# Second chunks of x, t and the weight product moved 128 bytes modulo 512 in a float32r attention and channel-mix kernel

### What is the reference?

```python
xn = layernorm(x)
k, q, v = (einsum('bsi,oi->bso', xn, W) + b for W, b in ((Wk, bk), (Wq, bq), (Wv, bv)))
scores = einsum('bqd,bkd->bqk', q, k) * 256 ** -0.5      # causal
attn = einsum('bqk,bkd->bqd', softmax(scores), v)
x_prev = concatenate([zeros, xn[:, :-1]], axis=1)
xr = mu_r * xn + (1 - mu_r) * x_prev
xk = mu_k * xn + (1 - mu_k) * x_prev
ffn = sigmoid(xr @ W_r.T) * (square(relu(xk @ W_k.T)) @ W_v.T)
out = x + attn + ffn
```

### Which lines change?

A helper `two_chunks` allocates a tile whose chunk stride is 96 columns (384 bytes) longer than the chunk, followed by a filler of 256 bytes, and returns a view of the columns in use. x, t and m get it, hi and lo each. The second chunk then lies 384 bytes, that is minus 128 modulo 512, from the first; each pair of tile and filler is a multiple of 512 bytes long. The fillers around x_lo (384 and 128 bytes), which had put x_lo minus 128 bytes from x_hi modulo 512, are gone, so x_lo begins at the same place modulo 512 as x_hi. All other tiles keep their places modulo 512, and the instructions and their order are the same.

```diff
+        STEP = 96
+
+        def two_chunks(name, cols):
+            tile = sb(name, [P, NC, cols + STEP], F32R)
+            sb("filler_" + name, [P, 64])
+            return tile[:, :, 0:cols]
+
         sb("filler_a", [P, 40])
-        x_hi = sb("x_hi", [P, NC, S], F32R)
-        sb("filler_xl", [P, 96])
-        x_lo = sb("x_lo", [P, NC, S], F32R)
-        sb("filler_x", [P, 32])
+        x_hi, x_lo = two_chunks("x_hi", S), two_chunks("x_lo", S)
...
-        t_hi, t_lo = sb("t_hi", [P, NC, S], F32R), sb("t_lo", [P, NC, S], F32R)
+        t_hi, t_lo = two_chunks("t_hi", S), two_chunks("t_lo", S)
...
         w_hi, w_lo = {}, {}
-        for names in (("m", "kf"), ("v", "r", "vf")):
+        w_hi["m"], w_lo["m"] = two_chunks("w_hi_m", D), two_chunks("w_lo_m", D)
+        for names in (("kf",), ("v", "r", "vf")):
             w_hi.update({n: sb(f"w_hi_{n}", [P, NC, D], F32R) for n in names})
             w_lo.update({n: sb(f"w_lo_{n}", [P, NC, D], F32R) for n in names})
-            if "m" in names:
+            if "kf" in names:
                 sb("filler_e", [P, 112])
```

### Where does the old version spend its time?

The page is one execution under the profiler, slowest core; times in us unless marked ns, Lnnn a source line. Parts: engine busy times, 40 slices in busy tenths (PEclk is TensorE's granted clock), DMA queues, the critical chain, the costliest instruction groups (busy, mean ns, idle before and its releaser), DMA issues.

```text
span 354.1 us, 7104 instructions
## 1 busy us (share of the span) xinstructions
PE 348.5 (98%) x2441; PEld 325.0 (92%) x2441; DVE 308.8 (87%) x672; ACT 271.1 (77%) x609; POOL 212.4 (60%) x178
## 2 busy tenths in 40 slices
PE   8999899999999999999999999999999999999996
PEld 6899899999899999989999998999999999999996
DVE  3799998989989899999989999898899989687855
ACT  4889779595977959697795968779597887958650
POOL 5474838295682839558283855828486582747551
PEclk9999999999999999999999999999999999999999
DMA  8606554685774758485565847657673744646003
GB/s 253 191 33 148 177 134 141 191 195 138 149 204 122 188 170 193 121 188 155 156 171 179 186 128 165 182 148 176 180 166 89 158 143 125 174 131 136 0 2 118
DMA packets 130291, 53.15 MB, mean 150 GB/s; under 512 B 108618, under 2 KB 126544, under 8 KB 130256
## 3 DMA queue, kind: packets, MB, share of 16 engines
q1 hardware_dynamic: 129552, 52.18, 56.1%
q10 hardware_dynamic: 544, 0.52, 0.6%
q0 software_dynamic: 160, 0.01, 0.0%
HBM read 27.14 MB, written 25.56 MB: 149 GB/s over the span
## 4 chain that ended last, share of the span: by engine, by line
PE 91%; ACT 4%; DMA 1%; POOL 1%; issue 1%; DVE 1%; DVEq 0%; POOLq 0%
PE psum L298 29%; PE psum L300 29%; PE psum L299 29%; PE psum L418 2%; DMA bias_rows<-in_L_attn_bv 1%; PE psum L380 1%; ACT probs L618 1%; POOL act_lo L950 1%; PE psum L366 1%; ACT prevr L543 1%; POOL bias_rows L880 0%; PE psum L341 0%; PE psum L443 0%; ACT xn L554 0%; POOL act L946 0%
## 5 line engine op out<-in xcount | busy, mean ns | idle before, releaser
L935 POOL TENSOR_TENSOR x_all<-x_all,gate 128x512 f32<-128x512 f32 x30 | 38.7, 1312 | 90.2 <-DVE x_all L813 90.2
L618 ACT ACTIVATE probs<-psum,neg_max 128x512 f32<-128x512 f32 (+1 forms) x64 | 33.5, 526 | 35.4 <-DVE neg_max L793 35.4
L906 POOL TENSOR_TENSOR mixk_lo<-mixk,mixk_hi 128x1024 fp32r<-128x1024 f32 x15 | 36.2, 2414 | 20.9 <-ACT mixk_hi L561 20.9
L298 PE MATMUL psum<-v_hi,pT_hi 128*128 128x256 f32 x160 | 45.6, 285 | 0.0
L299 PE MATMUL psum<-v_lo,pT_hi 128*128 128x256 f32 x160 | 44.3, 277 | 0.0
L300 PE MATMUL psum<-v_hi,pT_lo 128*128 128x256 f32 x160 | 44.2, 276 | 0.0
L950 POOL TENSOR_TENSOR act_lo<-act,act_hi 128x512 fp32r<-128x512 f32 x31 | 39.4, 1293 | 0.0
L906 POOL TENSOR_TENSOR mixr_lo<-mixr,mixr_hi 128x1024 fp32r<-128x1024 f32 x16 | 38.2, 2390 | 1.1 <-ACT mixr_hi L561 1.1
L298 PE MATMUL psum<-w_hi_vf,act_hi 128*128 128x256 f32 x128 | 35.6, 278 | 1.2 <-POOL act_lo L950 1.2
L946 POOL TENSOR_TENSOR act<-relu 128x512 f32<-128x512 f32 x32 | 32.7, 1042 | 5.7 <-ACT relu L625 5.7
L298 PE MATMUL psum<-w_hi_v,x_hi 128*128 128x256 f32 x128 | 35.6, 278 | 0.0
(11 more groups left out here) (129 smaller groups left out, 1258.3 us busy)
## 6 DMA issues: line engine op xcount, KB each, us to landing
prob_rows<-probs SPq DMA_DIRECT2D x15, 640.0 KB, 2.9
raw_w<-prob_rows SPq DMA_DIRECT2D x60, 160.0 KB, 4.2
x_all<-in_L_attn_x SPq DMA_DIRECT2D x15, 512.0 KB, 4.5
out<-x_all SPq DMA_DIRECT2D x15, 512.0 KB, 4.1
xn_rows<-xn SPq DMA_DIRECT2D x14, 512.0 KB, 2.6
raw_qk<-xn_rows SPq DMA_DIRECT2D x56, 128.0 KB, 3.3
x_all<-in_L_attn_x SPq DMA_DIRECT2D x2, 256.0 KB, 4.2
out<-x_all SPq DMA_DIRECT2D x4, 128.0 KB, 1.7
```

The costliest lines, as they stand in the source:

```text
L298: nc.tensor.matmul(dst, s_hi, m_hi, start=(n == 0), stop=False)
L618: nc.scalar.activation(probs[:, PROB_AT[i]:PROB_AT[i] + (i + 1) * P], score_tile(i, (i + 1) * P), ACT.Exp, bias=neg_max[:, i:i + 1], accum ...
L906: nc.gpsimd.tensor_tensor(lo[:, :, :], whole[:, :, :], f32(hi[:, :, :]), ALU.subtract).then_inc(lo_ready, 1)
L935: nc.gpsimd.tensor_tensor(x_all[:, b % SLOTS, two, :], x_all[:, b % SLOTS, two, :], gate[b % 2][:, two, :], ALU.add).then_inc(y_ready, 1)
```

### What were the times without the change?

| what | before |
|---|---|
| device time, median of 3 | 355.49 us (355.31 to 355.71) |
| the profiled execution's own time | 355.94 us |
| its span | 354.1 us |
| PE busy | 348.5 us (98%), 2441 matmuls |
| PEld (weight loads) busy | 325.0 us (92%), 2441 loads |
| DVE / ACT / POOL busy | 308.8 / 271.1 / 212.4 us |
| granted TensorE clock, all 40 slices | full (2.4 GHz) |
| chain that ended last | PE 91%, ACT 4%, DMA 1%, POOL 1% |
| all idle times of PE with a named releaser | 1.2 us <- POOL, 1.2 us <- DVE, 0.3 us <- DMA, once each |

### What was expected?

TensorE, busy 98% of the span at full clock, was taken as the bound, so only matmul pace could count: 355.5 - 0.9 (t) - 0.3 (scores) = 354.3 us, range 352.3 to 356.6.

### Did it help?

The edit hardly moved the run time (+0.48%).

The kernel takes 357.35 us after the change (6 runs, 356.99 to 357.87), against 355.63 us for the kernel before in the same rounds: a ratio of 1.0048, 95% interval 1.0037 to 1.0059. It is slower by 1.7 us; 354.3 us had been forecast.

The account below looks back on a forecast made before the run.

Parts of the forecast that it names:

- The term for t: Stage t: gaining the relation to its weights that keys has saves 0.06 us a batch, 0.9 us over 15 batches.
- The term for scores: Score matmuls: up to 0.1 us a batch, 1.5 us in all, could be gained; a fifth, 0.3 us, was taken.
- a count of favourable passes: Scores: passes loading x_lo's weights 128 bytes off moving t average 390 ns against 397; their number stays about the same.
- The premise for v: Stage v: it keeps its relation to its weights, so no gain or loss entered the sum.
- The slower way that was named: If x_lo's offset helps and the chunk crossing does not: 96 score passes lose 0.7 us, v 0.8 us; 357.0 us.

### Why was the prediction wrong?

**Main cause.** The kernel is 1.72 us slower because attention (probabilities times v, thirty matmuls a batch), which reads neither x, t nor m, runs in a slower repeating pattern: 3.617 us a batch instead of 3.498, 15 times, 1.78 us. t's new layout brings it on. With t's layout alone the kernel took 357.06 us and attention 3.617 us; with t alone undone in the changed kernel, attention went back to 3.498 us and the kernel to 356.30 us.

**The sum had terms for t and scores, a premise for v, and nothing for attention.** This is the step that failed: it took for granted, without a reason, that when only addresses move only the stages that read the moved x, t or m change pace, and the stage left out grew by 1.78 us. The pace of attention is not a property of its operands' places alone: with one 64-column matmul put ahead of it in the changed kernel, same addresses, its thirty matmuls took 3.49 us again, in 14 of 15 batches. In the last batch, where attention follows the channel mix and not scores, three of its matmuls took 0.353 us in the changed kernel, and 0.340 us at the same addresses when an extra matmul stood ahead of every t stage. Moving all other tiles to the places of the change, with x, t and m in their old layout, left the time at 355.54 us.

**The term for t: 0.06 us a batch to gain, since t gets the relation to its weights that keys has.** It did not gain: t went from 2.788 to 2.795 us, 0.1 us in all the other way, where 0.9 us of gain was forecast. That keys ran faster was read as an effect of layout from a single pair of stages. Yet keys itself, whose operands stay at the same places modulo 512, took from 2.720 us (t's layout alone) to 2.742 us (the whole change). With x's layout changed alone t gained 0.014 us a batch. And with only an extra matmul ahead of t, the v stage behind it changed from 2.779 to 2.756 us, so the way a stage is entered decides part of its pace. Why t stays slower than keys was not found.

**The term for scores: about 0.3 us to gain.** They gained 0.39 us (3.528 to 3.502 us a batch): right in sign and size. That does not prove the reason given, a count of favourable passes. The pass over t_lo that was counted as favourable went from a mean of 390 ns to 394. Changing x alone made scores 0.021 us longer, t alone 0.003 us shorter, and the whole change made them 0.026 us shorter: the parts do not add.

**The premise for v: it keeps its relation to its weights.** By the diff it does not: two of the four chunks of x_hi and x_lo move by 128 bytes modulo 512 against v's weights, which stay. v changed by 0.006 us, nearly nothing, but as a sum of two effects: x alone made it 0.046 us shorter and m's layout took that back. That it came out near zero was luck.

**The slower way that was named, 357.0 us,** came close to the measured 357.35 us by luck: it had scores and v grow by 1.5 us together, and scores shrank and v grew by only 0.1 us.

The page on TensorE of the Trainium skill ("TensorE: Matmul & The Clock Gate", Part 2, step 1) says that the engine has two independent read ports and that loading the next weights takes no read bandwidth from the running matmul. No run here shows who holds up whom, only that at full clock one and the same stream of load and matmul pairs runs at 113 or at 118 ns a pair. The same page of the Trainium skill ("Back-to-back issue gap") gives N / 2.4 + 2.5 ns between isolated matmuls, from which 109 ns is an estimate for 256 columns; the fast pattern here is 0.340 / 3 = 113 ns.

**What stays open:** what inside the chip holds the pattern (weight reads against moving reads, or something else) was not isolated, and the traffic of the other engines was not varied by itself. Nor is it known how t's layout brings the slow pattern on. That it acts through the way the scores stage, the one that reads t, hands over to attention is argued and not shown: t alone changed the length of scores by only 3 ns, and the last matmuls of scores begin at the same distances ahead of a slow attention as of a fast one, to 1 ns. m alone was not run; its cost is the difference between the changed kernel with t undone and the kernel with x's layout alone.

### What carries over to other kernels?

When one engine is busy without a wait, compare the pace of each stage in the trace, also of stages whose operands the change does not touch; a stage of equal matmuls can run at two paces. Try the parts of a layout change one by one: here x alone was 0.2% faster (355.02 us, ratio 0.9981, 0.9971 to 0.9990) and t alone 0.4% slower. A faster stage in the same kernel is no proof that its layout is what makes it fast; look first whether the same stage, with the same operands, runs at another pace elsewhere in the trace.

### What was not expected of the hardware?

- In these traces a run of equal weight-load and matmul pairs settles into a repeating pattern, at full clock and with no wait: 340 or 353 ns for three pairs of 256 columns. Attention kept the one it had after its first few matmuls until the stage ended, thirty matmuls on, and from the third batch on batches repeat to 3 ns. v changes over within the stage: in the kernel before, its first nine matmuls, from 200.74 to 201.81 us, are 119 ns apart and its other fifteen, to 203.51 us, 113 ns.
- One matmul of 64 columns, 0.11 us, moved attention from the slow pattern to the fast one in 14 of 15 batches and saved 0.12 us in each.
- DVE showed 5 to 7 us more busy time (308.8 to 314.2 and 315.7 us) in two kernels, of which the first was as fast as before and the second slower: not a cause.
